# Causal attention in a one-core kernel: row scores in pairs of PSUM banks, part of the mask on TensorE, and the group loop written out

**Profiler page.** One profiled execution on the slowest core, in us unless ns is written; L12 is line 12 of the kernel. 1 busy time (PEld: TensorE's weight loads), 2 busy tenths in 40 slices (PEclk: granted clock), 3 DMA queues, 4 the chain that ended last, 5 costly groups with the idle time before them and its releaser, 6 DMA issues. The chain is left out here.

```text
span 822.5 us, 16398 instructions
## 1 busy us (share of the span) xinstructions
PE 690.5 (84%) x4324; PEld 317.9 (39%) x4324; DVE 549.6 (67%) x1766; ACT 460.6 (56%) x1002; POOL 223.7 (27%) x329
## 2 busy tenths in 40 slices
PE   0744397999999989999979999999987879968984
PEld 0522022333333333333323333333323856845763
DVE  3998397888888868888868888888600758211222
ACT  1454003777777747767757777767875545334430
POOL 8557000122121121121121221221222001761454
PEclk9966555999999989999999999999998859997997
DMA  6233522010210110211210101100081500433530
GB/s 112 78 142 132 177 85 85 24 52 26 68 52 27 67 59 18 72 36 38 72 41 36 61 23 61 63 11 2 2 210 35 124 1 19 155 134 123 148 105 22
DMA packets 65323, 57.50 MB, mean 70 GB/s; under 512 B 31569, under 2 KB 58962, under 8 KB 62928
## 3 DMA queue, kind: packets, MB, share of 16 engines
q1 hardware_dynamic: 54080, 48.08, 19.1%
q0 software_dynamic: 2560, 6.03, 2.0%
q10 hardware_dynamic: 8592, 2.30, 1.3%
HBM read 34.65 MB, written 21.64 MB: 68 GB/s over the span
## 5 line engine op out<-in xcount | busy, mean ns | idle before, releaser
L818 ACT ACTIVATE probs<-psum 128x512 f32<-128x512 f32 (+3 forms) x768 | 323.5, 499 | 148.1 <-PE psum L728 144.8
L707 PE MATMUL psum<-KS,QS 72*128 72x512 bf16 (+3 forms) x768 | 245.6, 350 | 36.2 <-PEq L293 22.2
L872 DVE CUSTOM_DVE_ANT_0 psum<-psum,causal 128x128 f32<-128x128 f32 (+3 forms) x512 | 246.2, 504 | 39.5 <-PE psum L707 38.3
L728 PE MATMUL psum<-QS,KS 128*128 128x512 bf16 (+3 forms) x768 | 235.3, 334 | 9.4 <-ACT probs L818 5.2
L876 DVE TENSOR_REDUCE firstmax<-psum 128x1 f32<-128x512 f32 x256 | 176.0, 687 | 52.6 <-PE psum L707 52.1
L743 PE MATMUL psum<-probs,VS 128*32 128x512 f32 (+3 forms) x1536 | 166.8, 506 | 8.1 <-issue 7.4
L685 POOL TENSOR_SCALAR_AFFINE_SELECT probs<-probs 128x512 f32<-128x512 f32 x128 | 81.2, 634 | 320.5 <-ACT probs L818 320.5
L728 PEld LDWEIGHTS psum<-QS,KS 128*128 128x128 bf16 x768 | 73.1, 98 | 190.6 <-ACT probs L818 135.9
L707 PEld LDWEIGHTS psum<-KS,QS 72*128 72x128 bf16 x768 | 74.7, 99 | 132.4 <-DVE rowmax L872 43.2
L872 DVE DVE_READ_ACCUMULATOR2_ANT rowmax<- 128x1 f32 x512 | 72.1, 141 | 0.6
L1237 POOL DMA_INDIRECT sorted_rows<-rowbuf,slot x32 | 31.5, 985 | 69.3 <-DVE slot L1460 59.9
(11 more groups left out here) (160 smaller groups left out, 612.2 us busy)
## 6 DMA issues: line engine op xcount, KB each, us to landing
QS<-q_parts SPq DMA_DIRECT2D x48, 192.0 KB
KS<-k_parts SPq DMA_DIRECT2D x48, 192.0 KB
sorted_rows<-empty SPq DMA_DIRECT2D x1, 4112.0 KB, 17.9
w_s<-in_L_ffn_w_dram SPq DMA_DIRECT2D x16, 256.0 KB, 4.4
VS<-v_columns SPq DMA_DIRECT2D x16, 236.0 KB
q_parts<-parts SPq DMA_DIRECT2D x8, 384.0 KB, 2.6
k_parts<-parts SPq DMA_DIRECT2D x8, 384.0 KB, 3.3
v_columns<-vwin SPq DMA_DIRECT2D x8, 334.0 KB, 3.7
```

What stands on the lines that cost most here:

```text
L707: pe.matmul(rows[buf][:, 0:w], QS[0:STACK, g, h, qt * P:(qt + 1) * P], KS[0:STACK, g, h, c * 512:c * 512 + w], start=True, stop=True).then ...
L728: pe.matmul(cols[c % COLS][:, 0:n], KS[:, g, h, kt * P:(kt + 1) * P], QS[:, g, h, q0:q0 + n], start=True, stop=True).then_inc(s_cols, 1)
L818: act.activation(probs[:, r % 4, h, 0:n], cols[(r * HG + h) % COLS][:, 0:n], ACT.Exp).then_inc(s_exp, 1)
L872: dve.tensor_tensor_reduce(tile, tile, causal[:, 512 - n:], 1.0, MASKED, ALU.add, ALU.max, rowmax[:, w, qt, h:h + 1]).then_inc(s_max, 1)
```

**Timings so far.**

| what | value |
|---|---|
| median of 3 runs | 824.22 us |
| the profiled execution | 824.7 us, its span 822.5 us |
| TensorE matmul / VectorE / ScalarE busy over the span | 84% / 67% / 56% |
| row pieces (L707) / column pieces (L728) / values (L743) | 768 / 768 / 1536 records |
| first and last 20 us stretch with matmuls of values | 140 to 160 and 620 to 640 us |
| granted TensorE clock, 160 to 280 us | 1.00 |
| granted TensorE clock, 300 to 304 us | 0.50 |

**Computes.**

```
B, S, D, HEADS, HEAD = 4, 1024, 128, 16, 8
x = x + attn(layernorm(x))            # attn adds its own input again
x = x + mixture(layernorm(x))         # 8 experts, capacity 512, and a shared one

y = layernorm(x) * w + b
q, k, v = y @ wq, y @ wk, y @ wv      # per head, 8 wide
scores = q @ k.T / sqrt(8) + causal   # causal: -inf above the diagonal
weights = softmax(scores)
out = (weights @ v) @ wo + x
```

**Change tried.** The three row banks and one of the two output banks become two pairs of banks used in turn. A row unit is now two heads at once in a pair. Units of 128 and 256 columns still go through the masked maximum, one head at a time. For units of 384 and 512 columns that touch the diagonal, TensorE writes the mask triangle first and adds the scores onto it, and one plain maximum over the pair replaces two instructions; the whole pieces are reduced in pairs too. The outputs share one bank, which ScalarE has to empty before the next half; they and the maxima are turned in the pairs of the rows. The split maxima are turned by one transpose of 96 columns in place of eight of 12. The loop over the batches is gone: all 16 groups are written out on each engine. 82 row pieces come ahead of the first round.

```diff
-LEAD = 3
-ROWS = 3
+LEAD = 17
+BEFORE_TURN = 6
+MASKED_BY_PE = (2, 3)
...
-        rows = [psum[:, i] for i in range(ROWS)]
-        cols = [psum[:, ROWS + i] for i in range(COLS)]
-        outs = [psum[:, 6], psum[:, 7]]
+        cols = [psum[:, 4 + i] for i in range(COLS)]
+        outs = psum[:, 7]
...
+                def row_piece(buf, j, u, free):
+                    ...
+                    for x in range(2):
+                        h, bank = 2 * hs + x, psum[:, 2 * buf + x]
+                        if free[x] is not None:
+                            pe.wait_ge(*free[x])
+                        seeded = last and qt % 4 in MASKED_BY_PE
+                        if seeded:
+                            pe.matmul(bank[:, n - P:n], identb[:], triangle[:], start=True, stop=False, skip_group_check=True)
+                        piece = pe.matmul(bank[:, 0:n], QS[0:STACK, g, h, qt * P:(qt + 1) * P],
+                                          KS[0:STACK, g, h, k0:k0 + n], start=not seeded, stop=True, skip_group_check=True)
+                        piece.then_inc(s_rows, 1)
...
-                    for t in range(T):
-                        last = pe.transpose(dst[0:PARTS * HG, t * P:(t + 1) * P],
-                                            negm[:, g % 2, t].rearrange("p i h -> p (i h)"), identb[:])
+                    pe.transpose(psum[0:MROWS, 2 * buf].bitcast(BF16)[:, 0:P], negm[:, j % 2].rearrange("p c h t -> p (c h t)"),
+                                 identb[:]).then_inc(s_mturn, 1)
...
+                    if kt == 0 and 2 * i + qh > 0:
+                        pe.wait_ge(s_oevac, 2 * i + qh)
...
-                step(0, 0, G, None)
-                with pe.Fori(0, B - 1) as b:
-                    for g in range(G):
-                        step(*plus(b, g + 1), G, (b, g))
-                for g in range(1, G):
-                    step(B - 1, g, G - g, (B - 1, g - 1))
+                for i in range(GROUPS):
+                    for k in range(NR):
+                        values(i, k)
+                        j, r = divmod(i * NR + k + AHEAD, NR)
+                        for h in range(HG):
+                            if j < GROUPS:
+                                col(j, r, h)
+                            for n in slots[i, k, h]:
+                                fill(n)
...
+                    if by_halves(u):
+                        for x in range(2):
+                            wait_apart(dve, s_rows, done + x + 1, s_passed_dve)
+                            dve.tensor_tensor_reduce(pair[:, x], pair[:, x], causal[:, 512 - n:], 1.0, MASKED, ALU.add, ALU.max,
+                                                     c[:, x:x + 1]).then_inc(s_max, 1)
                     else:
+                        dve.wait_ge(s_rows, done + 2)
+                        dve.reduce_max(c, pair, AX.X).then_inc(s_max, 2)
```

More of the change, by code:

```diff
@@ L52, in attention_plan @@
[L52 to L85, removed]
-    return out
+    return rounds
@@ new lines, in row_units, with unit_width, unit_cost @@
+def row_units(tiles):
+    wide = [(qt, False, hs) for qt in range(tiles // 2, tiles) for hs in range(2)]
+    last = [(qt, True, hs) for hs in range(2) for qt in sorted(range(tiles), key=lambda t: -(t % 4))]
+    out = []
+    while wide or last:
+        out += last[:1] + wide[:1] + last[1:2]
+        wide, last = wide[1:], last[2:]
+    return out
+def unit_width(unit):
+    return (unit[0] % 4 + 1) * P if unit[1] else 512
+def unit_cost(unit):
+    return 2 * unit_width(unit) + (400 if unit[1] and unit[0] % 4 not in MASKED_BY_PE else 150)
@@ new lines, in attention_plan, with rows @@
+def attention_plan(rounds, units, groups, HG):
+    NR, NU = len(rounds), len(units)
+    def rows(j, u0, u1):
+        return [("row", j, u) for u in range(u0, u1)] if j < groups else []
+    ring = rows(0, 0, NU) + rows(1, 0, BEFORE_TURN) + [("turn", 0)] + rows(1, BEFORE_TURN, LEAD)
+    slots = {None: range(len(ring))}
+    ends = [max(k for k, r in enumerate(rounds) if r[0] == qh) for qh in range(2)]
+    out_cost = 1000
+    total = sum(unit_cost(u) for u in units) + 2 * out_cost
+    for i in range(groups):
+        work = rows(i + 1, LEAD, NU) + rows(i + 2, 0, BEFORE_TURN)
+        work += [("turn", i + 1)] * (i + 1 < groups) + rows(i + 2, BEFORE_TURN, LEAD)
+        cost = []
+        for k in range(NR):
+            for h in range(HG):
+                cost.append(rounds[(k + AHEAD) % NR][3] + 150 + (2 * rounds[k][3] if h == 0 else 0))
+        whole, spent, done, at = sum(cost), 0, 0, 0
+        for k in range(NR):
+            for h in range(HG):
+                begin = len(ring)
+                if i > 0 and (k, h) == (1, 2):
+                    ring.append(("out", i - 1, 1))
+                    done += out_cost
+                if (k, h) == (ends[0] + 2, 0):
+                    ring.append(("out", i, 0))
+                    done += out_cost
+                spent += cost[HG * k + h]
+                while at < len(work):
+                    need = unit_cost(units[work[at][2]]) if work[at][0] == "row" else 0
+                    if (done + need / 2) * whole > spent * total:
+                        break
+                    ring.append(work[at])
+                    done += need
+                    at += 1
+                if (k, h) == (NR - 1, HG - 1):
+                    ring += work[at:]
+                slots[i, k, h] = range(begin, len(ring))
+    slots["end"] = range(len(ring), len(ring) + 1)
+    ring.append(("out", groups - 1, 1))
+    return ring, slots
@@ L110, in build @@
     assert D == P and H * HD == P and S % 512 == 0
[L112 to L120, removed]
+    rounds = attention_rounds(S)
+    units = row_units(T)
+    ring, slots = attention_plan(rounds, units, B * G, HG)
+    NR, NU = len(rounds), len(units)
     diag = [r for r, (qh, kt, q0, n) in enumerate(rounds) if kt * P == q0]
@@ L541, in attention @@
     B, S, D, H, HD, HG, G, T, VW, VWIN, STACK = (L[n] for n in "B S D H HD HG G T VW VWIN STACK".split())
[L542 to L546, removed]
-    HQ = 512
[L548 to L573, removed]
+    rounds, units, ring, slots, NR, NU, diag = (L[n] for n in "rounds units ring slots NR NU diag".split())
+    GROUPS = B * G
+    HQ = 512
+    NT = HQ // P
+    NLD = 2 * PARTS + 1
+    MROWS = PARTS * HG * T
+    ends = [max(k for k, r in enumerate(rounds) if r[0] == qh) for qh in range(2)]
+    place = {n: at for at, ns in slots.items() for n in ns}
+    turn_at = {place[n]: (x[1], n % 2) for n, x in enumerate(ring) if x[0] == "turn"}
     with ExitStack() as ctx:
@@ L604, in attention, with by_halves, maxima_loaded @@
         s_pv = sem("s_pv")
-        s_oevac = [sem("s_oevac0"), sem("s_oevac1")]
-        s_oturn = [sem("s_oturn0"), sem("s_oturn1")]
+        s_oevac = sem("s_oevac")
+        s_oturn = sem("s_oturn")
         s_rden = sem("s_rden")
[L608 to L613, removed]
+        s_norm = sem("s_norm")
+        def by_halves(u):
+            return units[u][1] and units[u][0] % 4 not in MASKED_BY_PE
+        def maxima_loaded(j):
+            return s_ml[j % G], 16 * PARTS * (j // G + 1)
         with nc.Block() as block:
@@ L617, in _, with load_maxima @@
             def _(sp):
[L618 to L633, removed]
-                for g in range(G):
-                    sp.sem_inc(s_ml[g], 16)
+                def load_maxima(j):
+                    sp.wait_ge(s_mrow, j + 1)
+                    for p in range(PARTS):
+                        sp.dma_start(QS[STACK + p:STACK + p + 1, j % G].rearrange("p h (t q) -> p (h t) q", q=P),
+                                     mrow[p * HG * T:(p + 1) * HG * T, j % 2]).then_inc(s_ml[j % G], 16)
+                for j in range(1, 3):
+                    load(sp, *divmod(j, G))
                 for u in range(2):
                     sp.wait_ge(s_st[u], 16 * STORES * B)
[L638 to L643, removed]
+                load_maxima(0)
+                for i in range(GROUPS):
+                    if i + 3 < GROUPS:
+                        sp.wait_ge(s_pv, i * NR + 1)
+                        load(sp, *divmod(i + 3, G))
+                    if i + 1 < GROUPS:
+                        load_maxima(i + 1)
                 sp.dma_start(wo_s[:], wo).then_inc(s_proj, 16)
@@ L672, in step, with split_maxima @@
-                def step(b, g, left_groups):
-                    i = b * G + g
-                    masks = [r for r in range(AHEAD, NR)] + [NR + r for r in range(AHEAD)]
-                    for n, r in enumerate(masks):
-                        if r % NR in diag and (r < NR or left_groups > 1):
-                            mask(i + r // NR, r % NR)
-                        if n == 3 and left_groups > 1:
-                            split_maxima(*plus(b, g + 1))
+                def split_maxima(j):
+                    w, at = j % 2, 4 * j
+                    n, l = negm[:, w], left[:, w]
+                    wait_apart(pool, s_whole, j + 1, s_passed_pool)
```

(212 more changed lines are left out.)

187 lines of the change are left out of this document (43 added, 144 removed).

**Estimate beforehand.** It took attention as bound by TensorE, VectorE and ScalarE in lockstep, a group taking close to 30 us. Gains of 11 (loop), 7 (steady groups) and 2 us (lead-in) gave 804 us, in 8 of 10 cases 786 to 829 us.

**After the run.** Slower: a run takes 2.8% more time than it did.

The kernel after takes 847.37 us (846.23 to 847.77, 4 runs) against 824.03 us (822.10 to 824.71, 4 runs) of the kernel before in the same session: 1.0285 times as long, with a 95% interval of 1.0265 to 1.0305. That is 23.3 us slower. The profiled execution took 847.77 us, its span is 845.9 us.

A forecast was written before the change was run, and what follows sets the result against it.

The forecast's parts named there:

- The loop: Attention's loop over batches: it jumps back twice, so writing it out gives back about 11 us.
- VectorE's work: Steady attention groups: 48 instructions of a group become 32, at 0.16 us each partly overlapped, 1.4 to 2.4 us less.
- TensorE's triangles: Steady attention groups: 16 seeds of 128 columns add 0.85 us, 1.2 with weight loads; seven fewer transposes return about 0.4.
- the sum of the steady groups: Steady attention: VectorE relieved, TensorE burdened, turns holding row banks; about 0.5 us gain in some 14 groups, 7 us.
- The pieces ahead of the first round: Row pieces before attention's first round, paced by VectorE: a gain of about 2 us.
- The rival of the prediction: Attention: pair-wise release and two output turns cost 1.5 us in 16 groups, 835 us; chance of over 0.2% slower 0.21.

**Why the prediction was wrong.**

It forecast 804 us, 20 us faster, between 786 and 829 us. The kernel took 847.4 us, 23 us slower.

The main cause is the hand-over of row scores in pairs of PSUM banks. One VectorE instruction over two banks starts when TensorE has filled both, and frees both only at its end; with two pairs in all, one engine stands while the other works. With the same four banks but the plain maxima taken bank by bank, and each bank freed alone, the kernel took 827.0 us in place of 847.4 us, although VectorE then has 16 more instructions in each group. The group fell from 32.6 to 31.3 us. Second comes the single output bank: TensorE waits for ScalarE to copy it out before each half. With the copy taken from elsewhere and the wait gone the kernel took 836.4 us. With both edits it took 815.1 us and 30.3 us a group, so these two are 32.2 us, more than the whole loss.

Step by step:

- The loop. The prediction took 11 us for two jumps of a 3.5 us stop and a slow clock behind it. Right: the kernel before with only its loop written out took 813.2 against 823.1 us, 9.9 us less, and in the trace of the kernel before the jumps are 5.9 and 5.2 us of group time.
- VectorE's work. The prediction took 1.4 to 2.4 us a group off VectorE by 16 instructions fewer. The work did fall, from 102.4 to 89.0 us busy in 120 us, by the group times of 30.5 and 32.6 us from 26.0 to 24.2 us a group, so 1.8 us, inside the range, but not from fewer instructions alone. With the maxima taken bank by bank, which is 16 instructions more and nothing else, VectorE had 25.3 us a group, so joining two into one saved 1.1 us a group, less than the 1.4 us of the lower end; the other 0.7 us came with masks and maxima done in another way. The two durations from which the prediction took 0.16 us for an instruction were also of two kinds, a plain maximum and a masked one. And the saving was no gain in time: VectorE idled for 3.9 us more in a group, waiting for row scores.
- TensorE's triangles. The prediction took 0.85 to 1.2 us a group, less 0.4 for shorter turns. Without the triangle matmuls the kernel took 837.8 us and 31.8 us a group, so they cost 0.8 us there, the bare column time. The size was right; the 0.4 us of the turns was not measured by itself.
- The step that failed is the sum of the steady groups: a gain of 0.5 us in each of some 14 groups, 7 us. It measured a loss of 2.1 us a group, 27 us over 13 groups. The prediction added the work of engines that it had itself described as working in lockstep. By its own terms VectorE's saving exceeds TensorE's extra by 0.6 to 1.95 us a group, so a gain of 0.5 us leaves only 0.1 to 1.45 us for all waiting between them. It counted the turns that hold a pair, but put the pair-wise release only in its rival. And it read that ScalarE has to empty the one output bank and gave this no term at all, which alone was worth 11.0 us.
- The pieces ahead of the first round. The prediction took 2 us of gain. The first turn of outputs came 1.2 us later, at 160.1 in place of 158.9 us, so nothing was gained there. Here too the pairs are the reason: with the maxima taken bank by bank it came at 157.5 us.
- The end of attention has no term in the prediction and lost 8.8 us: its last three groups, from their first turn of outputs to the last, take 74.4 in place of 65.7 us. More than half is one misplaced wait: TensorE stands for 3.98 us at the last turn of maxima, and the granted clock of the 4 us around the end of this stand is 0.50, which is 1.2 GHz. With that turn moved eight column pieces later the end of attention was 5.4 us shorter, and the kernel took 843.2 us. With the maxima bank by bank and no wait for the output bank it was 2.0 us shorter. The remaining 1.4 us, an estimate that takes the two savings to add up, stay open.

The rival of the prediction named the mechanism: a pair is freed only when both halves are reduced, up to 1.5 us in 16 groups, 835 us. It was right in kind for the pairs, but too small: pairs and output bank together were worth 2.3 us a group (32.6 to 30.3), and the end of attention was not in it. The output bank it had only as the cost of turning the outputs, not as a wait for the copy.

The profile of before showed TensorE busy for 39.0 of 40 us, and the prediction leaned on that figure as "close to full", though it is a poor one. In the stretch from 440 to 560 us it was 116.9 us in 120 at 30.5 us a group, and 113.7 us with both edits at 30.3 us a group and nine more matmuls in each (16 triangles more, seven turns fewer). "Perfetto Trace Analysis" of the Trainium skill, section "Identifying the Most-Contended Engine", says that matmul busy time is a poor measure of how near TensorE is to its limit. The traces agree: the group with more matmuls took 0.2 us less, with a smaller figure.

What stays open: the triangles (0.8 us), the pairs (1.3 us) and the output bank (0.9 us) come to 3.0 us a group when each is taken out alone, more than the 2.1 us lost, as the change also saves work elsewhere. What the triangles cost when the maxima go bank by bank was not run; nor was a real second output bank, for which a column or row bank would have to be given up. The 0.9 us a group of the output bank is thus what that wait costs, not what a rearrangement would win.

**What to carry to other kernels.**

When two engines pass tiles through a few PSUM banks, count how long the producer waits for the first free bank and the consumer for the first full one, not only the instructions: here joining two instructions into one over two banks saved VectorE 1.1 us of work in a group and made the group 1.3 us longer. Before a buffer is taken away, give the wait that takes its place a term of its own. In a written-out schedule look at the last repetitions, where the work that used to hide a latency has run out.

**What the runs showed that was not expected.**

A hardware loop whose body is some 120 us long costs 5.2 to 5.9 us at each jump back, the stop and the slow clock behind it, and the same code written out for all groups cost about 0.1 us a group (30.5 to 30.6 us).

A plain maximum over two banks of 512 columns took 1.22 us, and two over one bank each, which take 0.68 us singly, took 1.29 us from start to end when one followed the other. So the joining is worth 0.07 us a pair, about 1.1 us for the 16 of a group. The fixed cost of 0.16 us, which a straight line through two durations gave, is thus in about half hidden when such instructions follow one another.
